# Row maxima of two attentions handed over in halves of eight heads, with the scores 12 units behind

### Which function is being tuned?

```python
x = x + _L1_attn_ref(_layernorm(x, axis=-1), L1_attn_Wq, L1_attn_Wk, L1_attn_Wv, L1_attn_Wo)
...
# inside, for layer 1:
logits = jnp.einsum('bhqd,bhkd->bhqk', q, k) * scale
logits = jnp.where(causal_mask, neg, logits)
attn = _softmax(logits, axis=-1)          # subtracts the maximum of each row
out = jnp.einsum('bhqk,bhkd->bhqd', attn, v)
# inside, for layer 3:
q = q * cos + _rotate_half(q) * sin
k = k * cos + _rotate_half(k) * sin
attn = jax.nn.softmax(jnp.einsum('bhqd,bhkd->bhqk', q, k) * scale, axis=-1)
```

### What does the change do?

The maxima are handed over when half of a sequence's units (two quads, eight heads) are done, by the same chain, twice in a sequence; LEAD falls from 20 to 12. The three parts of the first sequence's key are made on VectorE, while GpSimd makes those of its query. The clearing of `v` goes to VectorE, and that of the later slots of `kst` to the start of GpSimd's program. The other hunks shift the side work to free steps and renumber semaphores and buffers.

```diff
-    LEAD, LAG = STEPS + 4, 2
+    HALF = STEPS // 2
+    LEAD, LAG = HALF + 4, 2
...
-        side.setdefault(STEPS * s + LEAD, []).append(("value", s, 0))
-        side.setdefault(STEPS * s + STEPS, []).append(("maxima", s, 0))
-        splits.setdefault(STEPS * s + STEPS, []).append((s, 2, 0))
-        for kind, after in (("unturn0", 11), ("unturn1", 18), ("turn", 20), ("output", 22)):
+        side.setdefault(STEPS * s + LEAD - 2, []).append(("value", s, 0))
+        for half in range(2):
+            side.setdefault(STEPS * s + HALF * (half + 1), []).append(("maxima", s, half))
+            splits.setdefault(STEPS * s + HALF * (half + 1), []).append((s, 2, half))
+        for kind, after in (("unturn0", 11), ("unturn1", 19), ("turn", 21), ("output", 23)):
...
-                if n % STEPS == 0 and g == 0:
-                    pe.wait_ge(max_stacked[s % NSTACK], 16 * 2 * (s // NSTACK + 1))
+                if n % HALF == 0 and g == 0:
+                    pe.wait_ge(max_stacked[s % NSTACK][u // 2], 16 * 2 * (s // NSTACK + 1))
...
-                    mm = pe.transpose(ps_m[0:H, qt * P:(qt + 1) * P], mx[:, s % 2, qt, :], c["ident"][:])
+                    mm = pe.transpose(ps_m[0:H // 2, qt * P:(qt + 1) * P], mx[:, s % 2, qt, half, :], c["ident"][:])
...
             def stack_first_k():
-                act.wait_ge(parts_ready, 2)
+                act.wait_ge(first_k_split, 1)
...
+            def split_first_k():
+                left, part = full[:, 1, :], parts[:, PARTS:, :]
+                dve.wait_ge(full_ready, 2 * PER)
+                if rope:
+                    dve.wait_ge(loaded, 16 * NLOAD)
+                    dve.tensor_tensor(left, raw[:, 1, 0, :], cos[:], ALU.mult)
+                    dve.tensor_tensor(raw[:, 1, 1, :], raw[:, 1, 1, :], sin[:], ALU.mult)
+                    dve.drain()
+                    dve.tensor_tensor(left, left, raw[:, 1, 1, :], ALU.add)
+                    dve.drain()
+                dve.tensor_copy(part[:, 0, :], left)
...
+            dve.memset(v[:], 0.0)
...
                 if 0 <= norm_step(at) - AHEAD < NSEQ:
                     scaled(norm_step(at) - AHEAD)
+                if at == 2 * PER - 21:
+                    split_first_k()
...
+            pool.memset(kst[:, 1:], 1.0)
+            pool.drain().then_inc(all_filled, 1)
...
-                stack_maxima(s)
+                for half in range(2):
+                    stack_maxima(s, half)
```

More of the change, by code:

```diff
@@ L1149, in attention @@
     PER = (NPROJ - 1) // 2
-    FIRST, LAST = -25, UNITS + LEAD + LAG + 5
+    FIRST, LAST = -25, UNITS + LEAD + LAG + 6
     MEANS, CENTERED, AHEAD = 3, 4, 2
@@ L1189, in attention @@
         pt = ph.sb("pt", [P, NPT, G, SEQ])
-        mx = ph.sb("mx", [P, 2, TPS, H])
-        negmax = ph.sb("negmax", [H, SEQ])
-        nm = ph.sb("nm", [H, MAXROWS, SEQ], BF16)
+        mx = ph.sb("mx", [P, 2, TPS, 2, H // 2])
+        negmax = ph.sb("negmax", [H // 2, SEQ])
+        nm = ph.sb("nm", [H // 2, MAXROWS, SEQ], BF16)
         rsum = ph.sb("rsum", [P, 2, TPS, H // 2])
@@ L1197, in attention @@
         scratch = nc.dram_tensor(f"{name}_scratch", (2, P, 2 * PARTS, SEQ), BF16, kind="Internal").ap()
-        max_scratch = nc.dram_tensor(f"{name}_max_scratch", (2, H, MAXROWS, SEQ), BF16, kind="Internal").ap()
+        max_scratch = nc.dram_tensor(f"{name}_max_scratch", (2, 2, H // 2, MAXROWS, SEQ), BF16, kind="Internal").ap()
         src = {"q": wq, "k": wk, "v": wv}
@@ L1214, in attention @@
                                 "all_filled", "k_stored"))
+        first_k_split, v_filled = ph.sem("first_k_split"), ph.sem("v_filled")
+        splits_by_pool = lambda s, which: 2 * s + which + (1 if s == 0 else 0)
         centers = lambda b: ps_a[:, b % CENTERED, :] if b % CENTERED < RING else ps_o[:]
@@ L1217, in attention @@
         norm_step = lambda at: at - FIRST
-        stacked, max_stacked = ([ph.sem(f"{n}{i}") for i in range(NSTACK)] for n in ("stacked", "max_stacked"))
+        stacked = [ph.sem(f"stacked{i}") for i in range(NSTACK)]
+        max_stacked = [[ph.sem(f"max_stacked{i}_{half}") for half in range(2)] for i in range(NSTACK)]
         ctx.callback(clear, nc, ph.sems)
@@ L1284, in weigh, with turn_maxima @@
                 mm.then_inc(pv_done, 1)
-            def turn_maxima(s):
-                at_least(pe, emptied, fill["maxima", s, 0])
-                pe.wait_ge(maxed, s + 1)
+            def turn_maxima(s, half):
+                at_least(pe, emptied, fill["maxima", s, half])
+                pe.wait_ge(maxed, 2 * s + half + 1)
                 for qt in range(TPS):
-                    mm = pe.transpose(ps_m[0:H, qt * P:(qt + 1) * P], mx[:, s % 2, qt, :], c["ident"][:])
+                    mm = pe.transpose(ps_m[0:H // 2, qt * P:(qt + 1) * P], mx[:, s % 2, qt, half, :], c["ident"][:])
                 mm.then_inc(filled, 1)
@@ L1317, in aside @@
                     if kind == "maxima":
-                        turn_maxima(s)
+                        turn_maxima(s, n)
                     if kind in ("unturn0", "unturn1"):
@@ L1386, in take, with take_maxima @@
                 act.wait_ge(filled, fill["project", s, n] + 1)
-                at_least(act, full_taken, 2 * s - 1 + which)
+                if s == 1 and which == 1:
+                    act.wait_ge(first_k_split, 1)
+                elif s > 0:
+                    act.wait_ge(full_taken, splits_by_pool(s - 1, which))
                 act.copy(raw[:, which, swapped, :] if rope else full[:, which, :], ps_m[:]).then_inc(full_ready, 1)
                 act.drain().then_inc(emptied, 1)
[L1391 to L1394, removed]
+            def take_maxima(s, half):
+                act.wait_ge(filled, fill["maxima", s, half] + 1)
+                at_least(act, nm_ready, 2 * s + half)
+                act.activation(negmax[:], ps_m[0:H // 2, :], ACT.Copy, scale=-1.0).then_inc(negated, 1)
                 act.drain().then_inc(emptied, 1)
@@ L1398, in take_v @@
                 act.wait_ge(filled, fill["value", s, 0] + 1)
-                act.wait_ge(all_filled, 1)
+                act.wait_ge(v_filled, 1)
                 at_least(act, pv_done, (s - 1) * STEPS)
@@ L1426, in _ @@
                     if kind == "maxima":
-                        take_maxima(s)
+                        take_maxima(s, n)
                     if kind == "value":
@@ L1439, in maxima @@
                 wd = width(qt)
-                of = mx[:, s % 2, qt, 8 * par + i:8 * par + i + 1]
+                of = mx[:, s % 2, qt, u // 2, 4 * par + i % 4:4 * par + i % 4 + 1]
                 dve.wait_ge(a_ready, n * G + g + 1)
@@ L1463, in scaled @@
                 dve.tensor_tensor(cols(xnT, b), centers(b), rstd[:, b % CENTERED, :], ALU.mult).then_inc(normed, 1)
+            def split_first_k():
[9 more added lines that the diff above has]
+                dve.tensor_copy(part[:, 0, :], left)
+                dve.drain()
+                dve.tensor_tensor(left, left, part[:, 0, :], ALU.subtract)
+                dve.drain()
+                dve.tensor_copy(part[:, 1, :], left)
+                dve.drain()
+                dve.tensor_tensor(part[:, 2, :], left, part[:, 1, :], ALU.subtract)
+                dve.drain().then_inc(first_k_split, 1)
             dve.memset(epst[:], EPS).then_inc(eps_set, 1)
@@ L1467, in _ @@
                 dve.memset(maskw[:, 0:SEQ - P], 0.0)
-                dve.drain()
+            dve.memset(v[:], 0.0)
+            dve.drain()
+            for e in range(2):
+                dve.memset(v[:, :, :, :, e, 2 * e + 1, :], 1.0)
+            dve.drain().then_inc(v_filled, 1)
             for at in steps:
@@ L1476, in _ @@
                         maxima(unit_a(at), g)
-                    if at % STEPS == STEPS - 1:
+                    if at % HALF == HALF - 1:
                         dve.drain().then_inc(maxed, 1)
@@ L1519, in split, with split_maxima @@
                     pool.drain().then_inc(full_taken, 1)
-            def split_maxima(s):
-                pool.wait_ge(negated, s + 1)
-                at_least(pool, max_stored, 16 * s)
+            def split_maxima(s, half):
+                pool.wait_ge(negated, 2 * s + half + 1)
+                at_least(pool, max_stored, 16 * (2 * s + half))
                 pool.tensor_copy(nm[:, 0, :], negmax[:])
@@ L1534, in _ @@
                 for s, which, n in splits.get(at, []):
-                    if which < 2:
+                    if which < 2 and (s, which) != (0, 1):
                         split(s, which, n)
[L1537 to L1543, removed]
                     if which == 2:
-                        split_maxima(s)
+                        split_maxima(s, n)
         @block.sync
@@ L1549, in stack @@
             def stack(s):
-                sp.wait_ge(parts_ready, 2 * s + 2)
+                sp.wait_ge(parts_ready, splits_by_pool(s, 1))
                 if s >= 2:
@@ L1560, in stack, with stack_maxima @@
```

(20 more changed lines are left out.)

### Where does the old version spend its time?

How to read it: one execution, slowest core, us unless ns; L and a number is a source line. 1 busy time by engine, 2 the same in 40 slices (tenths; PEclk the granted TensorE clock), 3 DMA queues, 4 the chain that set the end, 5 groups by cost and what they waited for, 6 DMA issues and landing times. The chain is left out here.

```text
span 3423.7 us, 47123 instructions
## 1 busy us (share of the span) xinstructions
PE 2779.7 (81%) x15662; PEld 1343.9 (39%) x15662; DVE 1999.3 (58%) x3760; ACT 1716.5 (50%) x3798; POOL 1174.5 (34%) x1150
## 2 busy tenths in 40 slices
PE   8888944588888788878888877659999698987898
PEld 4488911222222344443444443444444122222433
DVE  4664378377672566533666623555555588881687
ACT  6517465435565566652667643322223167777222
POOL 0150333333332688840888820160000623301000
PEclk9998966758787899989999989969999589999799
DMA  1240000132211000000000000000000232210000
GB/s 47 36 81 8 4 0 0 37 57 57 58 30 30 20 1 2 2 1 0 1 2 2 1 1 6 1 29 1 1 1 11 55 58 48 39 30 25 0 1 25
DMA packets 91330, 69.29 MB, mean 20 GB/s; under 512 B 43128, under 2 KB 84752, under 8 KB 90864
## 3 DMA queue, kind: packets, MB, share of 16 engines
q1 hardware_dynamic: 89072, 63.92, 9.0%
q10 hardware_dynamic: 2016, 2.36, 0.3%
HBM read 46.85 MB, written 19.40 MB: 19 GB/s over the span
## 5 line engine op out<-in xcount | busy, mean ns | idle before, releaser
L1446 DVE TENSOR_REDUCE l3a_mx<-l3a_psa 128x1 f32<-128x512 f32 x512 | 320.4, 684 | 81.5 <-PE l3a_psa L1256 77.9
L1374 ACT ACTIVATE l3a_pt<-l3a_pss 128x512 f32<-128x512 f32 x512 | 270.4, 600 | 90.8 <-PE l3a_pss L1266 86.9
L1443 DVE CUSTOM_DVE_ANT_0 l1a_psa<-l1a_psa,l1a_maskw 128x384 f32<-128x384 f32 (+3 forms) x512 | 238.9, 520 | 110.7 <-PE l1a_psa L1256 108.6
L2307 PE MATMUL l1l_psm<-l1w_w,l1l_h 128*128 128x512 f32 x512 | 262.0, 637 | 22.7 <-POOLq L2524 21.5
L1374 ACT ACTIVATE l1a_pt<-l1a_pss 128x256 f32<-128x256 f32 (+3 forms) x512 | 190.1, 446 | 162.2 <-PE l1a_pss L1266 159.2
L2409 ACT ACTIVATE l1l_p<-l1l_pss,l1l_bias,l1l_rn 128x128 f32<-128x128 f32 x512 | 227.7, 454 | 35.2 <-DVE l1l_bias L2478 17.3
L1916 ACT ACTIVATE l2fx_sg<-l2fx_psa 128x512 f32<-128x512 f32 (+1 forms) x136 | 81.2, 597 | 249.9 <-PE l2fx_psa L1859 249.9
L2543 POOL TENSOR_TENSOR l1l_turnable<-l1l_prod 128x256 f32<-128x256 f32 x256 | 180.6, 727 | 31.1 <-issue 31.1
L2531 POOL TENSOR_TENSOR l1l_rn<-l1l_ss,l1l_half 128x16 f32<-128x16 f32 x64 | 187.2, 2925 | 9.7 <-issue 9.1
L2458 DVE TENSOR_REDUCE l1l_ss<-l1l_sq 128x8 f32<-128x512 f32 x128 | 87.5, 686 | 154.8 <-ACT l1l_sq L2392 154.3
L2468 DVE TENSOR_TENSOR l1l_prod<-l1l_psm,l1l_tables 128x1024 f32<-128x1024 f32 x128 | 156.7, 1224 | 15.7 <-issue 12.6
(11 more groups left out here) (539 smaller groups left out, 6256.2 us busy)
## 6 DMA issues: line engine op xcount, KB each, us to landing
l1a_qst<-l1a_scratch SPq DMA_DIRECT2D x96, 64.0 KB
l3a_qst<-l3a_scratch SPq DMA_DIRECT2D x96, 64.0 KB
l1a_scratch<-l1a_parts SPq DMA_DIRECT2D x7, 768.0 KB, 3.5
l1a_kst<-l1a_scratch SPq DMA_DIRECT2D x84, 64.0 KB
l3a_scratch<-l3a_parts SPq DMA_DIRECT2D x7, 768.0 KB, 3.5
l3a_kst<-l3a_scratch SPq DMA_DIRECT2D x84, 64.0 KB
l0t_w<-in_L_attn_toeplitz SPq DMA_DIRECT2D x32, 80.0 KB, 2.1
load_x<-in_L_attn_hidden_states SPq DMA_DIRECT2D x8, 256.0 KB, 4.4
```

The costliest lines, as they stand in the source:

```text
L1374: act.activation(pt[:, n % NPT, g, q_from(kt):SEQ], ps_s[:, (n * G + g) % RING, q_from(kt):SEQ], ACT.Exp, scale=SCALE).then_inc(exped, 1)
L1443: dve.tensor_tensor_reduce(ps_a[:, (n * G + g) % RING, 0:wd], ps_a[:, (n * G + g) % RING, 0:wd], maskw[:, SEQ - wd:], 1.0, -3e38, ALU.add, ...
L1446: dve.tensor_reduce(of, ps_a[:, (n * G + g) % RING, 0:wd], AX.X, ALU.max).then_inc(a_taken, 1)
L2307: mm = pe.matmul(ps, h[:, b % 2, first:first + P], w[:, part * INNER:(part + 1) * INNER], start=True, stop=True)
```

### How long did it take before?

| what | value |
|---|---|
| time, median of 3 | 3408.74 us (3404.85 to 3417.98) |
| time of the profiled execution | 3425.43 us |
| its span | 3423.7 us |
| mean granted TensorE clock, share of full | 0.886 |
| busy: TensorE / VectorE / ScalarE / GpSimd | 2779.7 / 1999.3 / 1716.5 / 1174.5 us |
| `l3a`, 2745 to 3080 us: TensorE / VectorE / ScalarE busy | 300.33 / 285.44 / 255.22 of 335 us |
| `l3a`, 2688 to 2745 us: TensorE / VectorE busy, granted clock | 53.91 / 47.41 of 57 us, 0.50 |
| `l1a`, 745 to 1040 us: TensorE / VectorE busy, granted clock | 254.41 / 210.32 of 295 us, 0.81 |

### Faster or slower?

The edit hardly moved the run time (-0.48%).

The changed kernel takes 3395.6 us in the median of 7 runs (3381.51 to 3403.87); the kernel before, run beside it, took 3416.09 us (3404.85 to 3419.89). The ratio is 0.9952, with a 95% interval of 0.9933 to 0.9971: 0.5% faster, about 16 to 20 us. The traced execution of the kernel before (3425.43 us) is slower than any of its timed ones, and 7.6 of the 27.9 us between the spans of the two traces lie outside the two attentions, so times are compared by the ratio to the kernel before as it ran beside each kernel, and the traces only stretch by stretch.

What follows compares the result with a forecast made beforehand. In layer 3 the prediction took VectorE to pace the head, ScalarE the tail, and TensorE to be nearly full in the middle. Its terms, 31 + 3 - 9 = 25 us less, gave 3384 us, between 3364 and 3406.

Steps and rivals of the forecast that it cites:

- Eight units moved, 31 us: Both attentions: eight units leave head and tail each, eight join the middle; 17.8 us less in layer 3, 13.5 in layer 1.
- VectorE set the pace through all of layer 3's head: Layer 3's head, where only maxima run: VectorE sets the pace, at 2.74 us a unit.
- I add nothing: Wait for the maxima's load at handovers: 0.9 us a time, mostly hidden later, so counted as nothing.
- strongest counter-case: New handovers: small loads queue behind stacking transfers, TensorE waits 3 us at each of 16; about 3440 us; slower given 0.07.
- Half of the transposes' time, 9 us: 16 more handovers, four transposes each, 1.1 us of TensorE; half counted because TensorE alone does not bind the middle.
- The start, 3 us: Layer 3's start: VectorE could have the key's parts some 4 us earlier, 3 us counted; layer 1 nothing.
- The sum: Whole kernel: 31 + 3 - 9 = 25 us less, 3384 us; faster by over 0.5% given 0.64.

### Why was the prediction right, and where a step missed?

**The main cause.** The kernel is faster because the scores follow the maxima at 12 units in place of 20; of an attention's 128 units this leaves 12 in place of 20 where only maxima run (the head), and as many where only scores run (the tail). With the halved handovers kept and only the distance put back to 20, the kernel took 3412.6 us, a ratio to the kernel before of 1.0022 (1.0005 to 1.0039), against 0.9952 (0.9933 to 0.9971) with the distance of 12. The distance is worth 0.7%, about 24 us (15 to 33 by the two intervals), and without it the rest of the change loses. No distance between 12 and 20 was run.

**Eight units moved, 31 us: the mechanism was right.** The prediction took eight units out of the head and eight out of the tail, and put eight into the middle, where both passes run, each at its old pace: 17.8 us less in layer 3 and 13.5 us in layer 1. The tails came out near that pace (30.7 us for 12 units in layer 3, 2.56 each; 32.1 us in layer 1, where 31.0 were forecast). The heads did not: 36.9 us in layer 3 and 28.3 us in layer 1, where the old pace gives 32.9 and 24.2. Nor does VectorE set the pace through all of layer 3's head, as the prediction had it: before the change VectorE was busy for 20.69 of the first 21.3 us there, but for 18.08 of the next 24, and TensorE for 22.37.

**"I add nothing" for the wait for the loads: this step failed.** The maxima go through DRAM, by a store and then loads, and four units after the last maximum TensorE needs them. Its weight loads waited 30.5 us for them in both layers, against 7.6 us before. The prediction had named the cause as its strongest counter-case: the handover comes while the stacking loads, which bring the next sequence's query and key, are moving (it had the small loads queue behind them; it was the store in front of these). It priced that at 3 us for each of 16 new handovers and then left it out of the sum. It is 23 us over 16, 1.4 us on average, very uneven: 3.6 to 5.5 us at five handovers, 0.6 to 2.1 us at eight, and nothing at the others. Layer 3's first store took 11.0 us from issue to landing. With 20 of the 24 stacking loads of each sequence but the first left out, every store there landed within 1.5 us, the wait was 3.8 us in layer 3 and gone in layer 1, and the kernel took 3373.2 us, a ratio of 0.9905 (0.9884 to 0.9926): 16 us below the whole change. So the waits took some 16 us (6 to 26 by the intervals) of what the distance could give, beside the 24 us that it kept. Two things blur this figure: that kernel also clears slots of `qst`, and its two starts were together 5.1 us longer, and layer 1's middle ran at a granted clock of 0.86 there and 0.83 in the whole change. In layer 3, where the clock was the same, head, middle and tail became 11.5 us shorter for 12.1 us less of the wait. With the scores 20 units behind, the same store took 12.4 us and nobody waited for it: a distance of four units after the last maximum leaves no room for it beside these loads, one of twelve does.

**Half of the transposes' time, 9 us: not settled.** Each new handover brings four transposes on TensorE. The kernel with halved handovers at 20 units stands 0.0026, or 9 us, above the one that has only the new start, in which VectorE makes the first key's parts (1.0022, 1.0005 to 1.0039, against 0.9996, 0.9975 to 1.0016), but the intervals overlap. In layer 3's middle nothing of it is seen: 330.1 us with 16 handovers, 333.3 and 332.0 us with 8. In layer 1 the middle was 12 us longer (315.9 against 303.9 us), at a granted clock of 0.83 against 0.85, and that stretch moves by 10 us with the clock without any change of the work. Whether the added transposes cost anything is open. TensorE also stops at them for VectorE's last maximum, which the prediction did not count, and at a distance of 12 these stops grew (TensorE's waits in layer 3's middle; total, times, longest, before and after; in layer 1's they went from 8.3 to 19.1 us):

```profile
PE l3a_psm L1290 <- DVEq L1459: 6.0, 6, 1.1
```

```profile
PE l3a_psm L1295 <- DVEq L1467: 13.0, 13, 1.1
```

Yet with the few stacking loads, where they are as long (13.0 us), a unit of that middle costs 3.06 us, against 3.07 before the change. So in layer 3 neither the transposes nor these stops show as lost time.

**The start, 3 us: right in size, too small to count.** The first key's parts on VectorE brought the key's store in layer 3 forward by 3.4 us and the first product for the maxima by 4.3 us, counted from the attention's first product. Layer 1's start moved by 1.4 us down to 1.6 us up in the three kernels with the new start that keep all loads on their queue. With nothing but the new start the kernel took 3408.89 us beside 3406.48, a ratio of 0.9996.

**The sum.** 25 us less was forecast; 20 us was measured between the medians, 16 us by the ratio. In the traces head, middle and tail of both layers gave 17.6 us in place of the 31 (with layer 1's middle at a granted clock of 0.83, and 0.80 before). In layer 3 they gave 8.7 in place of 17.8 us: 9.1 us short, for 10.4 us more wait of the weight loads. The 9 us set aside for transposes, of which layer 3's middle shows nothing, left room for part of these waits. That the sum came as near as it did is in part luck.

### What carries over to other kernels?

When two passes follow each other at a distance, shortening it gains, for each unit, what the head and the tail cost in excess of the middle; both can be read from the first and last starts of the two passes. But price the handover under the traffic that runs at its new moment, not at its old one: a store that lands within 1.5 us with few loads about took 11 us beside the stacking loads, and a wait that a long distance hides appears when the distance is cut. Giving the small transfer another queue is no cure by itself. With the maxima on ScalarE's queue TensorE's wait fell to 7.2 us, but the store still took 6.9 and 8.8 us beside the loads, ScalarE stood still while it waited, and the kernel took 3412.71 us, a ratio of 1.0023 (1.0000 to 1.0047); which of its waits cost that time is not shown.

### What did the runs show of the hardware?

A 16 KB store from SBUF to DRAM landed within 1.5 us where few loads ran, and after 11.0 us behind what was left of 24 loads of 64 KB, issued in the 9 us before it on the same queue; on another queue, with these loads under way, it took 6.9 and 8.8 us. That a queue of its own helped so little there was not expected.

The mean granted clock of one and the same stretch, layer 1's middle, was 0.80 in the trace of the kernel before and 0.85 in that of the kernel with nothing but the new start, which has the same instructions on TensorE there, and the stretch took 313.9 and 303.9 us. The heads ran at 0.50 throughout, the lower of the two levels (1.2 GHz), and TensorE was busy for 30.68 of 36.90 us of layer 3's head after the change; the middle of layer 3 reached 0.98 and the tail 1.00, the upper level.

A VectorE cast of 128x512 f32 to bf16 took 0.43 us in the whole change, and 5.37 us in layer 3 and 6.09 us in layer 1 of the kernel with few stacking loads, where it ran during a 6.9 us memset of GpSimd.
